# The global net's three layers moved behind the last K product, and the exponentials of tiles 6 and 7 ahead of them

## The edit

On TensorE K product 7 now stands ahead of the global layers, and these stand around the two halves of value product 1. On ScalarE the exponentials of tiles 6 and 7 and the scaling of `d_own` stand ahead of the table change to Gelu and the three global steps. On VectorE the maximum of tile 7, the start values, the merge of the states, the scan of `o` and the exponents' arguments stand ahead of `alpha` and the first update of the state.

```diff
 scalar
             exponentials(5)
+            exponentials(6)
+            act.wait_ge(s_mix0, 2 * M)
+            for m in range(M):
+                S.activation(d_own[:, m, :], d_own[:, m, :], ACT.Copy, scale=scalar(R_MIX, m)).then_inc(s_rscale, 1)
+            exponentials(7)
 
 
             S.preload_act_table(ACT.Gelu)
...
             act.wait_ge(s_const, 2)
             global_act(2)
             S.preload_act_table_set(EXP_LN_SET)
-            exponentials(6)
-            act.wait_ge(s_mix0, 2 * M)
-            for m in range(M):
-                S.activation(d_own[:, m, :], d_own[:, m, :], ACT.Copy, scale=scalar(R_MIX, m)).then_inc(s_rscale, 1)
-            exponentials(7)
 
             act.wait_ge(s_merge, 4)
 vector
             tile_max(6)
 
+            tile_max(7)
+
+
+            dve.wait_ge(s_vadd, len(POOL_V))
+            scan_starts()
+            merge_states()
+            scan_o()
+            exponents()
             dve.wait_ge(s_ga, 3)
             dve.wait_ge(s_const, 6)
             V.tensor_tensor(alpha[:, :], range_sign[:, :], g_tanh[:, :], ALU.mult).then_inc(s_alpha, 1)
...
             coupling(0)
             turn(0)
             update(0)
-            tile_max(7)
-
-
-            dve.wait_ge(s_vadd, len(POOL_V))
-            scan_starts()
-            merge_states()
-            scan_o()
-            exponents()
             weighted_v(1)
 tensor
             project_k(6)
+            project_k(7)
+
             global_layer(0)
+            project_v(1, (0,))
             global_layer(1)
+            project_v(1, (1,))
             global_layer(2)
-            project_k(7)
-
-            project_v(1)
             project_v(2)
             layer1(1)
             project_v(3)
```

## The program it belongs to

```python
xn = _layernorm(x, axis=-1)
# recurrence: token shift, three mixes, three projections, a stabilized scan
k = einsum(xk, Wk); v = einsum(xv, Wv); r = einsum(xr, Wr)
rwkv = sigmoid(r) * wkv(time_decay, time_first, k, v)
s = einsum(rwkv, Wo)
# coupled net
gf = sigmoid(gelu(gelu(mean(xn) @ gc_w1 + gc_b1) @ gc_w2 + gc_b2) @ gc_w3 + gc_b3)   # global net
out = xn
for _ in range(3):
    tf = sigmoid(gelu(gelu(gelu(out @ cn_w1 + ..) @ cn_w2 + ..) @ cn_w3 + ..) @ cn_w4 + ..)
    coupling = 0.1 + adaptive_range * (0.7 * gf + 0.3 * tf - 0.5) * 2.0
    out = out + coupling * twist(out)
return x + s * silu(out)
```

## Baseline

| | |
|---|---|
| median time, slowest core | 129.5 us (129.39 to 129.66, 3 runs) |
| time of the profiled execution | 129.8 us |
| its span, slowest core (7) | 128.0 us; the eight cores 126.7 to 128.0 |
| mean granted TensorE clock | 0.952 to 0.959 |
| PE busy | 108.2 us (85%) |
| DVE busy | 91.3 us (71%) |
| ACT busy | 75.8 us (59%) |
| POOL busy | 40.5 us (32%) |

### Its profile

One profiled execution on the slowest core, in us unless ns is written; L12 is line 12 of the kernel. 1 busy time (PEld: TensorE's weight loads), 2 busy tenths in 40 slices (PEclk: granted clock), 3 DMA queues, 4 the chain that ended last, 5 costly groups with the idle time before them and its releaser, 6 DMA issues.

```text
span 128.0 us, 1256 instructions; the slowest of 8 cores (126.7 to 128.0 us)
## 1 busy us (share of the span) xinstructions
PE 108.2 (85%) x332; PEld 53.9 (42%) x332; DVE 91.3 (71%) x208; ACT 75.8 (59%) x138; POOL 40.5 (32%) x75
## 2 busy tenths in 40 slices
PE   2994599999999959987879999995999995999900
PEld 2983245354465535525364444442344441424200
DVE  0247099986369798553958099999999999626991
ACT  0308978889667979797959042996230299216030
POOL 5256659869970799041000600000000000000030
PEclk9999779999999999999975699999999999999998
DMA  2899999500000000000000000000000040000004
GB/s 69 196 269 336 271 267 301 162 0 5 5 0 0 0 0 0 0 0 0 0 0 0 0 0 5 0 0 0 3 0 0 0 164 0 0 0 0 0 0 164
DMA packets 7404, 7.09 MB, mean 55 GB/s; under 512 B 787, under 2 KB 6883, under 8 KB 7398
## 3 DMA queue, kind: packets, MB, share of 16 engines
q1 hardware_dynamic: 7216, 6.98, 18.6%
q10 hardware_dynamic: 182, 0.05, 0.3%
HBM read 6.50 MB, written 0.52 MB: 55 GB/s over the span
## 4 chain that ended last, share of the span: by engine, by line
PE 54%; ACT 23%; DVE 9%; issue 6%; DMA 4%; POOL 2%; SPq 0%; DVEq 0%; ACTq 0%; POOLq 0%
PE ps L998 18%; PE ps L1025 15%; PE ps L985 5%; PE ps L1071 5%; PE ps L1064 4%; DMA x_all<-x 4%; PE ps L1022 2%; ACT weight L517 2%; ACT mixed L618 2%; ACT h L497 2%; ACT x_all L488 2%; DVE prev_v L786 2%; ACT weight L489 2%; ACT xn_stage L477 2%; PE ps L1085 1%
## 5 line engine op out<-in xcount | busy, mean ns | idle before, releaser
L998 PE MATMUL ps<-x_all,w_kvr 128*128 128x512 f32 x64 | 29.4, 599 | 0.0
L1025 PE MATMUL ps<-mixed,w_kvr 128*128 128x512 f32 x56 | 29.0, 643 | 0.0
L998 PEld LDWEIGHTS ps<-x_all,w_kvr 128*128 128x128 f32 x64 | 11.8, 190 | 14.8 <-issue 14.8
L461 POOL TENSOR_TENSOR h<-h,x_all 128x512 f32<-128x512 f32 x1 | 1.3, 1266 | 50.9 <-DVE h L961 50.9
L701 DVE SCALAR_TENSOR_TENSOR mixed<-ps,vecs,weight 128x512 f32<-128x512 f32 x14 | 10.5, 749 | 8.4 <-ACT weight L489 8.3
L1025 PEld LDWEIGHTS ps<-mixed,w_kvr 128*128 128x128 f32 x56 | 11.7, 210 | 10.8 <-issue 8.6
L665 DVE BATCH_NORM_STATS2 stats<-x_all 128x6 f32<-128x256 f32 x32 | 11.3, 414 | 5.6 <-DMA x_all<-x 5.6
L485 ACT ACTIVATE prev_v<-ps,one_minus 128x512 f32<-128x512 f32 x14 | 9.7, 690 | 6.0 <-PE ps L985 5.9
L711 DVE TENSOR_REDUCE neg_o<-ps 128x2 f32<-128x1024 f32 x7 | 8.5, 1216 | 6.3 <-PE ps L1025 6.3
L415 POOL TENSOR_SCALAR xn_stage<-x_all,neg_mean,rstd 128x256 f32<-128x256 f32 x20 | 12.7, 644 | 0.7 <-PE ps L985 0.7
L985 PE MATMUL ps<-ident,xn_stage 128*128 128x128 f32 x64 | 8.6, 276 | 4.9 <-ACT xn_stage L477 4.6
(11 more groups left out here) (141 smaller groups left out, 169.0 us busy)
## 6 DMA issues: line engine op xcount, KB each, us to landing
x_all<-x SPq DMA_DIRECT2D x7, 512.0 KB, 9.7
x_all<-x SPq DMA_DIRECT2D x2, 256.0 KB, 4.3
x_all<-x_own_t SPq DMA_DIRECT2D x1, 512.0 KB, 3.2
out<-h SPq DMA_DIRECT2D x2, 256.0 KB, 2.1
w_c<-cn_w SPq DMA_DIRECT2D x1, 256.0 KB, 7.9
w_kvr<-wk_t SPq DMA_DIRECT2D x1, 256.0 KB, 8.1
w_kvr<-wv_t SPq DMA_DIRECT2D x1, 256.0 KB, 9.1
w_kvr<-wr_t SPq DMA_DIRECT2D x1, 256.0 KB, 4.2
```

What stands on the lines that cost most here:

```text
L998: last = mm(ps[:, pair + m, :], w_kvr[:, w, k, m * P:(m + 1) * P], src[:, k, :], start=(k == 0), stop=(k == M - 1))
L1025: last = mm(ps[:, k_pair(n) + m, :], w_kvr[:, 0, k, columns], mixed[:, ring(n, 0), k, :], start=False, stop=(k == M - 1))
```

## Expected

TensorE runs dry 2.6 us before the last K product, which then runs at slow clock while VectorE and ScalarE wait. Sum 129.5 - 3.2 = 126.3, stated as 126.6; range 125.9 to 129.3, faster 0.86.

## Measured

The edit saved 0.67% of the run time.

| | before | after |
|---|---|---|
| median time, slowest core | 129.5 us (129.37 to 129.66) | 128.74 us (128.29 to 128.74) |
| ratio | | 0.9933, 95% interval 0.9907 to 0.996 |
| span of the profiled execution, slowest core | 128.0 | 126.9 |
| spans of the eight cores | 126.7 to 128.0 | 125.0 to 126.9 |

The change is a gain of 0.76 us. 126.6 had been forecast, 2.9 us less than before. Executions in which cores of one die ran at a lower granted clock throughout, which happened with most of the kernels here, are left out of all times here.

What follows compares the result with a forecast made beforehand.

Steps and rivals of the forecast that it cites:

- K product 7 follows at once, and max, exponentials, table load and the global layers follow from it.: K product 7 ends near 67.4 us, max at 68.6, global layers start at 71.3, relus near 76.0 instead of 79.27.
- Layer 1 of the second cycle waits only some 0.4 us for the state.: VectorE's state update, now after its exponents, comes near 78.6 us and delays layer 1 by some 0.4 us.
- The clock stays full, or else some 2.5 us of the gain are lost.: TensorE's new 2.1 us stretch may slow the clock; another 7 us at half clock leaves 0.7 us gain.
- the secondary case of the forecast, 128.8: Kernel time if TensorE's clock again runs at half for another 7 us: gain only 0.7 us; no chance given.
- The 3.2 us that the slowest core's path gains come off the kernel's time.: Layer 2 of the second cycle starts near 85.2 us instead of 88.39; this 3.2 us comes off 129.5.

## Looking back

### Why the prediction was wrong

The forecast was a gain of 2.9 us, to 126.6; the change gave 0.76 us (129.5 to 128.74). The direction was right, the size was off by a factor of nearly four.

The main cause of the measured gain is TensorE's clock. The old order leaves TensorE with only one-column matmuls and waits for 2.6 us while the global net's three layers run, and then, in the trace, the clock was down to half (1.2 GHz instead of 2.4) for 3.4 or 6.8 us on seven of eight cores, under the last K product, where everything waits for it; this delayed layer 2 of the second cycle by 0.7 or 2.3 us against the eighth core, which had full clock there. With the change, the pause stands behind the last K product: two cores kept the full clock, six lost 3.4 us of it later, for 0.2 to 0.7 us of delay. What shows this is the old order with repeated matmul work in its two pauses, which kept the clock full: it needs 66.4 us from K product 6 to the end (67.0 less 0.69 for the repeated work), the changed one at full clock 66.1. It took 129.1 us, as long as the old order without that work beside it, so the clock got back paid for its 0.69 us. So the order itself is worth about 0.2 us, and the rest is clock. The 2.6 us that TensorE no longer waits are there (at full clock the max of tile 7 ends 9.3 us after the start of K product 6 instead of 11.9), but they do not reach layer 2: ScalarE's relus come 0.9 us earlier (16.7 instead of 17.6), as both table changes and the global steps now stand between them and the max, and layer 2 only 0.1 us earlier (26.64 instead of 26.76), as layer 1 waits for the state. The Trainium skill, "TensorE: Matmul & The Clock Gate", "What's actually happening", says that half rate is what an idle array falls back to and that the switching is not aligned with the kernel's start; the traces agree, with the same instructions on eight cores and 0, 3.4 or 6.8 us of half clock.

Step by step, with times counted from the start of K product 6:

- *K product 7 follows at once, and max, exponentials, table load and the global layers follow from it.* Right. K product 7 starts at 3.66 us instead of 6.5 to 6.7, and ScalarE's first step of the global net at 12.1, where the forecast had 12.0. ScalarE's relus behind the table change start at 16.72 at full clock, where the forecast had 16.7.
- *Layer 1 of the second cycle waits only some 0.4 us for the state.* Missed by 1.0 us. At full clock it waited 1.1 us and started at 19.7, where the forecast had 18.7. The term that was put at nothing is GpSimd's add on `d_own` (2.17 us), which starts when ScalarE has scaled `d_own` behind the exponentials of tile 6: it falls on VectorE's two 7-column instructions for `cand`, right behind the max of tile 7, which took 1.40 us together instead of 0.36. The short 0.36 of the slowest core before was itself owed to the slow clock: there the max of tile 7 ended so late that the add was over. On the one core of the kernel before that had full clock in this stretch, and on all eight when repeated work kept it full, they took 1.35 us in the old order too. With the scaling moved ahead of these exponentials in the changed kernel they took 0.36 again, layer 1 came at 18.65 and layer 2 at 25.82 instead of 26.64, 0.8 us earlier. The forecast for that point was 25.9. Whether the old order would gain as much from this move was not tried. The Trainium skill, "SBUF — State Buffer", "Who interferes with whom", says that a VectorE instruction with two SBUF inputs contends with a GpSimd instruction that reads SBUF, since its second input comes over the shared read interface; the trace agrees: `cand` reads `vecs` and `neg_o`, and ended 0.2 us behind the add, while the max, which reads PSUM, was not held up.
- *The clock stays full, or else some 2.5 us of the gain are lost.* Both halves missed. It did not stay full on six of eight cores, but with the pause filled by repeated work layer 2 came only 0.2 to 0.7 us earlier. The forecast charged most of 3.4 us of lost TensorE time to the path; in fact the clock was half for 3.4 us, not for 7, and layer 1 was waiting 1.1 us for the late state anyway, which hid part of the loss. With `cand` short again the same 3.4 us at half clock cost 1.0 to 1.5 us. That the secondary case of the forecast, 128.8, lies beside the measured 128.74 is therefore no confirmation of it.
- *The 3.2 us that the slowest core's path gains come off the kernel's time.* This is the largest miss. The path was read from one core of one execution, with 6.8 us of late half clock: 29.07 us from K product 6 to layer 2. The change takes 2.4 us off such a core when it leaves it no late slow period. But cores 2, 3 and 6, which had 6.8 us of half clock early, at 12 to 20 us, and came to K product 6 at 59.6 to 60.3 us of the span, had only 3.4 us late and needed 27.45. The change takes 0.6 to 0.8 us off these, which is the size of the measured gain, and cores like them are the slowest now: core 7 after starts K product 6 at 60.58 us, 1.26 us later than core 7 before. In numbers for the slowest core: forecast 3.2; less 1.0 for the state and the late clock (26.86 instead of 25.9); less 1.26 for the start of K product 6; plus 0.1 behind layer 2: 1.1 us, the difference of the spans, 128.0 and 126.9. The 0.76 us of the medians is smaller still, as the traced execution of the kernel before was one of its slower ones (129.8 us).

The last point has its own check: with the late clock kept full and GpSimd's add out of the way, the path from K product 6 to layer 2 was 25.82 us on all cores, the full 3.2 us that had been forecast against 29.07, and yet the kernel was 1.3% faster than before (0.9871, 0.9829 to 0.9912), about 1.7 us, not 3.2. The cores that are slowest in its trace are the four that had 6.8 us of half clock at 12 to 20 us (spans 125.2 to 125.5, against 123.6 for the core that had none), and no edit here touched these periods; that removing them would bring the rest was not tried.

### What to carry to other kernels

When a stretch of the slowest core holds a slow clock, look at the same stretch on all cores before pricing its removal: the time is that of the slowest, and the next slowest may have paid elsewhere. Price an order at full clock and the clock apart from it, by the core that happens to have no slow period, or by filling the pause with repeated work. When one engine gets faster, look also at what a third engine is doing where the work now lands: two tiny instructions that came to stand beside a side add of 2.17 us cost 0.8 us.

### What the hardware showed that was not expected

- Slow periods of TensorE's clock came in lengths of 3.4 and 6.8 us. In the kernel before, four cores had 3.4 us early and 6.8 late, three had 6.8 early and 3.4 late (core 5 had 3.4 and 3.4), so in that execution the early and the late loss added up to 10.2 us on seven of eight.
- Taking away one slow period can bring the next. In the kernel before the pause ahead of layer 2, at 86 us, was 1.4 us long on the seven cores that had been slow before it, and left the clock alone. On core 5, which came to it at full clock, it was 2.4 us long (84.18 to 86.56 us), and the clock fell; with the earlier slow period filled away it was as long on all cores and fell on four of eight, at 1.6 us each.
- A 7-column VectorE instruction took 1.26 us instead of 0.22 beside a GpSimd add of two SBUF tiles. At half clock in the kernel before the add was over in time, so a part of what the full clock gives back, 1.0 us, is lost to it in either order.
